# Deformable attention behind an int8 layer: norm, queries and offsets by halves of the tokens, with GpSimd's part and the key guard moved

**Trace summary.** How to read it: one execution, slowest core, us unless ns; L and a number is a source line. 1 busy time by engine, 2 the same in 40 slices (tenths; PEclk the granted TensorE clock), 3 DMA queues, 4 the chain that set the end, 5 groups by cost and what they waited for, 6 DMA issues and landing times.

```text
span 476.7 us, 8639 instructions
## 1 busy us (share of the span) xinstructions
PE 398.6 (84%) x3401; PEld 263.3 (55%) x3401; DVE 364.0 (76%) x803; ACT 247.0 (52%) x424; POOL 109.0 (23%) x95
## 2 busy tenths in 40 slices
PE   3998989999999979784788888899999995868046
PEld 1665656566666657652354556475567763643045
DVE  3899646558445587888779986999899689687985
ACT  3765753333322333551788785865867324434931
POOL 3100000007970010008991544021330134000000
PEclk9999999999999999897999999999999998789659
DMA  7980000000000000062000002000000000000001
GB/s 237 355 288 3 2 1 1 1 0 1 0 1 1 0 3 2 1 244 109 2 1 0 3 1 67 0 2 0 2 1 1 2 0 3 1 0 0 1 0 45
DMA packets 11084, 16.51 MB, mean 35 GB/s; under 512 B 5274, under 2 KB 9764, under 8 KB 10148
## 3 DMA queue, kind: packets, MB, share of 16 engines
q1 hardware_dynamic: 10756, 15.17, 9.1%
q10 hardware_dynamic: 288, 0.79, 0.5%
HBM read 15.43 MB, written 0.52 MB: 33 GB/s over the span
## 4 chain that ended last, share of the span: by engine, by line
PE 50%; DVE 29%; ACT 11%; issue 7%; DMA 1%; POOL 1%; POOLq 0%; DVEq 0%; ACTq 0%
PE ps L808 7%; PE ps L813 7%; PE ps L847 7%; PE ps L2007 4%; PE ps L241 3%; PE ps L1659 2%; DVE arena L613 2%; PE ps L1997 2%; DVE arena L616 2%; PE ps L1645 2%; PE ps L2034 1%; DVE arena L635 1%; DVE stats L251 1%; DMA ctx_fm<-in_ctx_fm 1%; DVE arena L1800 1%
## 5 line engine op out<-in xcount | busy, mean ns | idle before, releaser
L926 DVE SCALAR_TENSOR_TENSOR arena<-ps,cols,arena 128x512 f32<-128x512 f32 x40 | 29.7, 750 | 42.4 <-PE ps L813 38.0
L822 ACT ACTIVATE arena<-ps,cols 128x512 f32<-128x512 f32 x40 | 27.4, 687 | 63.9 <-PE ps L808 63.8
L241 PE MATMUL ps<-const 128*128 128x256 f32 x170 | 43.0, 402 | 7.4 <-ACT arena L2590 4.4
L1800 DVE TENSOR_SCALAR arena<-ps 128x512 f32<-128x512 f32 x56 | 36.6, 684 | 9.2 <-PE ps L1645 5.2
L847 PEld LDWEIGHTS ps<-weights,arena 128*128 128x128 f32 x320 | 38.6, 192 | 8.1 <-issue 8.0
L241 PEld LDWEIGHTS ps<-const 128*128 128x128 f32 x170 | 32.4, 198 | 16.4 <-ACT arena L2590 4.7
L847 PE MATMUL ps<-weights,arena 128*128 128x128 f32 x320 | 39.2, 276 | 0.2 <-DVE x_tm L915 0.2
L813 PE MATMUL ps<-h_fm,weights 128*128 128x512 f32 x80 | 37.7, 593 | 0.7 <-DVE arena L926 0.7
L808 PE MATMUL ps<-h_fm,weights 128*128 128x512 f32 x80 | 37.7, 594 | 0.6 <-ACT h_fm L382 0.6
L1997 PE MATMUL ps<-h_fm,weights 128*128 128x512 f32 x64 | 30.3, 606 | 2.7 <-ACT arena L2375 1.9
L1645 PE MATMUL ps<-l2buf,picks_b 128*128 128x256 bf16 x160 | 26.6, 285 | 5.2 <-DVE arena L1800 3.7
(11 more groups left out here) (391 smaller groups left out, 877.1 us busy)
## 6 DMA issues: line engine op xcount, KB each, us to landing
weights<-in_moe_w SPq DMA_DIRECT2D x2, 2048.0 KB, 10.1
weights<-in_moe_w SPq DMA_DIRECT2D x3, 1280.0 KB
l2buf<-in_picks SPq DMA_DIRECT2D x1, 1664.0 KB, 8.2
rows<-in_rows SPq DMA_DIRECT2D x1, 1024.0 KB, 13.5
x_tm<-in_x SPq DMA_DIRECT2D x2, 256.0 KB, 5.2
ctx_fm<-in_ctx_fm ACTq DMA_DIRECT2D x1, 512.0 KB, 5.9
ctx_tm<-in_ctx SPq DMA_DIRECT2D x1, 512.0 KB, 14.3
mats<-in_mats SPq DMA_DIRECT2D x1, 512.0 KB, 14.7
```

Of the source, the lines that this page charges most:

```text
L241: PE.matmul(ps[:, bank, 0:256], ident, const[:, 0:256], start=True, stop=True)
L822: AC.activation(silu[:, k, :], ps[:, k, :], ACT.Silu, bias=bias_col(0, e, k)).then_inc(silu_ok, 1)
L926: V.scalar_tensor_tensor(out=glu[:, u % 2, k, :], in0=ps[:, 2 + k, :], scalar=bias_col(1, e, k), in1=silu[:, k, :], op0=ALU.add, op1=ALU.m ...
L1800: V.tensor_scalar(hat_rows(u, c), ps[:, m % 3, :], 0.0, 1.0, ALU.max, ALU.min).then_inc(near_ok, 1)
```

**Old kernel.**

| what | value |
|---|---|
| median of 3 runs | 478.88 us |
| the profiled execution's own time | 478.52 us |
| its span | 476.7 us |
| PE (TensorE) busy | 398.6 us, 84% |
| DVE (VectorE) busy | 364.0 us, 76% |
| ACT (ScalarE) busy | 247.0 us, 52% |
| POOL (GpSimd) busy | 109.0 us, 23% |
| granted TensorE clock, 204 to 216 us | 1.00 |
| granted TensorE clock, 216 to 222 us | 0.86 |
| granted TensorE clock, 222 to 228 us | 0.57 |
| PE busy in 216 to 222 us | 0.98 us |
| granted TensorE clock, 234 to 324 us | 1.00 |

**Computes.**

```python
# layer 4, int8 linear: h = norm(x); x = x + y*x_scale*weight_scale + bias
# layer 5, deformable attention: 16 heads, 8 features each, 5 points per query
h = norm(x)                               # 1024 tokens x 128
q = h @ Wq + bq
off = q @ Woff + boff                     # 16 heads x 5 points
pos = (off + reference_point) reduced by each pair's step   # "positions"
k_s, v_s = linear interpolation of keys and values at pos (hat functions, zero outside)
p = softmax(q . k_s / sqrt(8)) over the 5 points
x = x + (sum p * v_s) @ Wo + bo
# layer 7's keys: finite values pass; nan -> 0, inf -> 1e4, -inf -> -1e4
```

**Change tried.** Two objects of the class below, which the kernel already uses elsewhere, take the place of the norm over all tokens. For each half of the tokens the norm, the turn, the queries and the offsets run by themselves; the first half's are woven into layer 4's last vector work. The offsets go to banks 2 and 5 of PSUM, in column halves. GpSimd's positions now wait for the end of VectorE's. ScalarE's load of the table for the exponential goes from ahead of the queries to behind the first copy of positions. The guard of layer 7's keys is cut in three: its first three operations behind the first ten hats, the sum in step 14 and the predicated copy in step 15 of the loop. The third move of positions goes from the start of step 1 to its end. Nine of eleven filler matmuls ahead of the norm are dropped.

```diff
@@ -1248,18 +1248,33 @@
                 dve_link(V.tensor_tensor(low, low, high, ALU.add))
                 dve_link(V.copy_predicated(v, nonf, low))
 
-        def keep_last_keys(act):
-
-            for k in range(2):
+        def keep_last_keys(act, halves):
+
+            for k in halves:
                 act.wait_ge(l3_keys[0], k + 1)
                 AC.activation(k_fm[:, 512 * k:512 * k + 512], ps[:, k, :], ACT.Identity,
                               bias=col("L3_xattn_b_k")).then_inc(l3_keys[1], 1)
 
+        keys_bounded = []
+
+        def bound_last_keys(dve):
+
+            dve.wait_ge(l3_keys[1], 2)
+            nonf = wn[:].rearrange("p c i -> p (c i)")[:, 0:1024].bitcast(I32)
+            V.tensor_scalar(nonf, k_fm[:], 0.0, 0.0, ALU.mult, ALU.not_equal)
+            V.tensor_scalar(h_fm[:], k_fm[:], 0.0, 1e4, ALU.max, ALU.min)
+            keys_bounded.append(dve_mark(V.tensor_scalar(q_fm[:], k_fm[:], 0.0, -1e4, ALU.min, ALU.max)))
+
+        def join_last_keys(dve):
+
+            dve.wait_ge(dve_chain, keys_bounded[0])
+            keys_bounded.append(dve_mark(V.tensor_tensor(h_fm[:], h_fm[:], q_fm[:], ALU.add)))
+
         def guard_last_keys(dve):
 
-            dve.wait_ge(l3_keys[1], 2)
-            guard(k_fm[:], T, (l2buf[:, 5632:6656], l2buf[:, 6656:7680], wn[:].rearrange("p c i -> p (c i)")[:, 0:1024]))
-            keys_guarded.append(chained["dve"])
+            nonf = wn[:].rearrange("p c i -> p (c i)")[:, 0:1024].bitcast(I32)
+            dve.wait_ge(dve_chain, keys_bounded[1])
+            keys_guarded.append(dve_mark(V.copy_predicated(k_fm[:], nonf, h_fm[:])))
 
         def last_values(pe, g):
 
@@ -1309,10 +1324,18 @@
                     dve.wait_ge(y_ps, k + 1)
                     dve_link(V.tensor_tensor(y[:, r], ps[:, 2 + k, :].rearrange("p (j c) -> p j c", j=4),
                                              over(xs[:, r], 2, D), ALU.mult))
+                    if k == 1:
+                        first_norm.factors(dve)
+                        first_norm.apply_on_dve(dve, (0, 1))
                     dve_link(V.tensor_tensor(y[:, r], y[:, r], over(row("L1_ffn_weight_scale"), 1, 4), ALU.mult))
                     dve_link(V.tensor_tensor(x_tm[:, r], x_tm[:, r], y[:, r], ALU.add))
                     all_stats(range(4 * k, 4 * k + 4))
+                    if k == 0:
+                        first_norm.moments(dve)
                 V.sem_inc(x_done, 1)
+                second_norm.moments(dve)
+                second_norm.factors(dve)
+                second_norm.apply_on_dve(dve, (0, 1))
 
             @block.tensor
             def _(pe):
@@ -1347,9 +1370,8 @@
                 for k in range(2):
                     PE.matmul(ps[:, k, :], mat("L3_xattn_W_k"), ctx_fm[:, 512 * k:512 * k + 512],
                               start=True, stop=True).then_inc(l3_keys[0], 1)
-                stay_busy(pe, 8, 4)
-                pe.wait_ge(stat_ready, norm + 1)
-                stay_busy(pe, 3, 4)
+                stay_busy(pe, 2, 4)
+                first_norm.turn(pe, 4)
 
             @block.scalar
             def _(act):
@@ -1360,8 +1382,13 @@
                     act.wait_ge(wT_ps, k + 1)
                     AC.activation(wT[:, c0:c1, :].rearrange("p c k -> p (c k)"), ps[:, bank, 0:P * (c1 - c0)], ACT.Copy)\
                         .then_inc(wT_ok, 1)
-                keep_last_keys(act)
-
+                first_norm.root(act)
+                keep_last_keys(act, (0,))
+                first_norm.apply_on_act(act, (2, 3))
+                keep_last_keys(act, (1,))
+                first_norm.keep_turned(act, 4)
+
+        first_norm, second_norm = HalfNorm(0), HalfNorm(1)
         int8_linear(3)
 
 
@@ -1422,27 +1449,45 @@
 
                 return m + 1 - on_act(m)
 
-            layernorm()
+            OFF_BANKS = (2, 5)
 
             @block.tensor
             def _(pe):
-                for k in range(2):
-                    wait_h_fm(pe, k)
+                def queries(k):
                     PE.matmul(ps[:, 6 + k, :], mat("L2_xattn_Wq"), h_fm[:, 512 * k:512 * k + 512],
                               start=True, stop=True).then_inc(q_ps, 1)
-                pe.wait_ge(q_sb, 2)
-                qv = q_fm[:].rearrange("p (j b q) -> p j b q", j=NT, b=2)
-                for g in range(2):
-                    for b in range(2):
-                        ins = PE.matmul(ps[S * b:S * b + S, 2 + g, :], woff[:, g, :], qv[:, :, b, :], start=True, stop=True)
-                    ins.then_inc(off_ps, 1)
-                pe.wait_ge(l3_keys[1], 2)
-                for j in range(NT):
-                    for b in range(2):
-                        c = (j // 2) * 256 + P * b
-                        ins = PE.matmul(ps[S * (j % 2):S * (j % 2) + S, c // 512, c % 512:c % 512 + P],
-                                        h_fm[:, P * j + S * b:P * j + S * b + S], mat("L2_xattn_Wq"), start=True, stop=True)
-                ins.then_inc(qt_ps, 1)
+
+                def queries_by_rows(k):
+                    pe.wait_ge(l3_keys[1], k + 1)
+                    for j in range(4 * k, 4 * k + 4):
+                        for b in range(2):
+                            c = (j // 2) * 256 + P * b
+                            ins = PE.matmul(ps[S * (j % 2):S * (j % 2) + S, c // 512, c % 512:c % 512 + P],
+                                            h_fm[:, P * j + S * b:P * j + S * b + S], mat("L2_xattn_Wq"),
+                                            start=True, stop=True)
+                    ins.then_inc(qt_ps, 1)
+
+                def offsets(k):
+                    pe.wait_ge(q_sb, k + 1)
+                    if k == 1:
+                        pe.wait_ge(off_sb, 2)
+                    qv = q_fm[:].rearrange("p (j b q) -> p j b q", j=NT, b=2)
+                    for g in range(2):
+                        for b in range(2):
+                            ins = PE.matmul(ps[S * b:S * b + S, OFF_BANKS[g], 256 * k:256 * k + 256], woff[:, g, :],
+                                            qv[:, 4 * k:4 * k + 4, b, :], start=True, stop=True)
+                        ins.then_inc(off_ps, 1)
+
+                first_norm.wait_turned(pe)
+                pe.wait_ge(wT_ok, 3)
+                queries(0)
+                queries_by_rows(0)
+                offsets(0)
+                second_norm.turn(pe, 4)
+                second_norm.wait_turned(pe)
+                queries(1)
+                queries_by_rows(1)
+                offsets(1)
 
 
 
@@ -1498,15 +1543,24 @@
 
             @block.scalar
             def _(act):
-                AC.activation(warm, const[:, C_BIAS1:C_BIAS1 + 1], ACT.Exp)
-                for k in range(2):
+                def keep_queries(k):
                     act.wait_ge(q_ps, k + 1)
                     AC.activation(q_fm[:, 512 * k:512 * k + 512], ps[:, 6 + k, :], ACT.Identity,
                                   bias=col("L2_xattn_bq")).then_inc(q_sb, 1)
-                for g in range(2):
-                    act.wait_ge(off_ps, g + 1)
-                    AC.activation(off[g], ps[:, 2 + g, :], ACT.Identity,
-                                  bias=cols[:, NC_EXP + 4 * NQ + g:NC_EXP + 4 * NQ + g + 1]).then_inc(off_sb, 1)
+
+                def keep_offsets(k):
+                    for g in range(2):
+                        act.wait_ge(off_ps, 2 * k + g + 1)
+                        AC.activation(off[g][:, 256 * k:256 * k + 256], ps[:, OFF_BANKS[g], 256 * k:256 * k + 256], ACT.Identity,
+                                      bias=cols[:, NC_EXP + 4 * NQ + g:NC_EXP + 4 * NQ + g + 1]).then_inc(off_sb, 1)
+
+                keep_queries(0)
+                second_norm.root(act)
+                keep_offsets(0)
+                second_norm.apply_on_act(act, (2, 3))
+                second_norm.keep_turned(act, 4)
+                keep_queries(1)
+                keep_offsets(1)
 
             def positions(eng, E, link, g, pairs, done):
 
@@ -1516,7 +1570,7 @@
                 def jq(v):
                     return v.rearrange("p (j q) -> p j q", q=S)
 
-                eng.wait_ge(off_sb, g + 1)
+                eng.wait_ge(off_sb, 2 * (pairs.start // 4) + g + 1)
                 eng.wait_ge(scales_ok, 2)
                 ref = over(const[:, C_REF:C_REF + S], 1, pairs.stop - pairs.start)
                 sg, iv, st = over(sign[:, pairs], 2, S), over(sinv[:, pairs], 2, S), over(sstep[:, pairs], 2, S)
@@ -1567,6 +1621,7 @@
 
             @block.gpsimd
             def _(pool):
+                pool.wait_ge(parts_ok, 1)
                 positions(pool, G, pool_link, 1, slice(0, 4), parts1_ok)
                 positions(pool, G, pool_link, 0, slice(4, 8), parts1_ok)
                 positions(pool, G, pool_link, 1, slice(4, 8), parts1_ok)
@@ -1579,15 +1634,15 @@
 
             @block.vector
             def _(dve):
-                guard_last_keys(dve)
                 positions(dve, V, dve_link, 0, slice(0, 4), parts_ok)
 
-                dve.wait_ge(qt_ps, 1)
```

(37 more changed lines are left out.)

**Forecast.** One chain, from the last tiles' statistics to the first hats, was taken to bound the kernel, not a busy engine. Gains of 5.4 and 2.2 us less 2.1 given back make 5.5: 478.9 to 473.4 us, range 471.0 to 476.8.

**Effect.** Run time went down by 1.1%.

The changed kernel took 475.29 us, median of five executions (471.51, 475.25, 475.29, 475.42, 475.50), against 478.88 before (five executions, 478.50 to 480.20): a ratio of 0.989, 95% interval 0.9862 to 0.9919. That is 3.6 us less by the medians and 5.3 by the ratio, for the ratio on record is not the quotient of the two medians (0.9925). The forecast was 473.4 us, with a range of 471.0 to 476.8.

A forecast was written before the change was run, and what follows sets the result against it.

The forecast's parts named there:

- The earlier start: Start of VectorE's positions for the first half: near 209.7 us in place of 215.15, 5.4 us earlier with the half norm.
- GpSimd beside VectorE: VectorE's positions: with GpSimd held back they take 5.3 us in place of 7.5, 2.2 us less.
- The costs given back: Table load 0.7 us, third move about 1 us, GpSimd's first block perhaps 0.4 us; 2.1 us taken off the gain.
- The third move at the end of step 1: Loop's step 1: the move of positions at its end stops TensorE for about 1 us.
- The table load behind the first copy of positions: Between the first copy of positions and ScalarE's hats: the load now stands there and costs about 0.7 us.
- GpSimd's blocks coming late: Loop running ahead while GpSimd starts about when it did: its first block is just in time, perhaps 0.4 us lost.
- The key guard's parts: VectorE's idle times: parts of 2.1, then 1.2 and 1.3 us fit into idle times of 2.39 and 2.01 us.
- the sum of 5.5 us: Whole kernel: first hats 7.6 us earlier less 2.1 given back, carried through the full loop, 478.9 to 473.4 us.
- the strongest way to the other side: Queries and first loop steps: low TensorE clock and waits for GpSimd's blocks give 481 us; slower by over 0.5%: 0.04.

**Why the prediction was right, and where its sum was off.**

**The main cause.** The change shortens one chain, from the end of the int8 layer to the first hats of the deformable attention. At full TensorE clock it puts the loop 6.5 us ahead: from the clip of the quantised input to the last attention's first values the kernel before needed 104.0 us, the changed one 97.5 (196.72 to 300.68, and 196.66 to 294.12). The median kept only part of it: 3.6 us in the first measurement (478.88 to 475.29; 5.3 by the ratio on record, 0.989) and 5.5 and 3.0 us in two later ones; over all three 475.4 against 479.9. What is missing goes with TensorE's clock, and the traces show it in two places. One is between the two halves, where the change leaves TensorE idle and drops nine fillers: in a traced execution of 475.45 us this cost 3.2 us. The other is in layers ahead, which the change doesn't touch: an execution of 474.51 us was 2.9 us late there. Eight fillers of about 0.5 us, two behind each turn (transposition) and four behind the first half's offsets, brought the median to 472.58 us (ratio 0.9849, 0.9822 to 0.9875), and all six executions lay within 1.0 us. That the first place holds most of the missing gain is likely by this, but not shown: the changed kernel had no execution beside those six, and the intervals overlap.

**The earlier start, forecast 5.4 us: right.** The forecast put the start of VectorE's positions at 209.7 us; it was 209.81, 5.34 us earlier, and with GpSimd's wait taken out it stood the same distance behind the clip (13.16 us, against 13.15). This half waits no more for the other half's scaling, statistics and norm, nor for the load of the exponential's table; how much each of these gave was not measured apart.

**GpSimd beside VectorE, forecast 2.2 us: right.** The positions took 7.52 us before and 5.29 after. With the wait alone, added to the kernel before, they took 5.30; with the wait taken from the changed kernel, 7.43. So GpSimd's company costs VectorE 2.1 to 2.2 us here. By the medians the wait was worth 2.0 us in the kernel before (480.17 to 478.22) and 1.6 in the changed one (476.31 to 474.68). In the trace of the former only 0.5 us of it was left at the last attention: the clock was 0.50 from 222 to 232 us there, and the first sampling matmuls took 2.36 us in place of 1.28. The Trainium skill, "SBUF — State Buffer", section "SBUF: two separate sides", says that the two engines share one port pair as an exclusive lock, which VectorE takes for an operation in a 2-port mode, or with two inputs in SBUF while GpSimd's operation reads SBUF. The trace agrees as far as it reaches: operations with two SBUF inputs took up to 0.79 or 0.88 us in place of 0.43 beside GpSimd, and one-input operations from SBUF to SBUF 0.61 or 0.72 in place of 0.29, while the hats, which read PSUM, took 0.62 to 0.69 us each with and without it.

**The costs given back, forecast 2.1 us: one right, two not seen, one left out.** These are read from the traces; no run took one of these parts back alone.
- The third move at the end of step 1 cost 1.08 us: the shift of the sampling matmuls fell from 8.04 us (236.33 to 228.29) to 6.96 (240.10 to 233.14) between the two that now have it between them. The forecast had about 1.
- The table load behind the first copy of positions was given 0.7 us and showed nothing net: the first hat came 8.03 us earlier and the last of the first ten ended 8.06 us earlier (229.63 to 221.57). The load did hold ScalarE from 216.40 to 217.68. But the kernel before moved these positions and made these hats at a granted clock of 0.57 (222 to 228 us), behind 6 us with 0.98 us of TensorE work, and the changed kernel at 1.00: the first move's matmuls took 0.50 us in place of 0.80, and the first hat gained 0.46 us more than the end of the positions (8.03 to 7.57). This gain stood in no term of the forecast. It may also have covered the load's cost behind the first hat; no run shows the two apart.
- GpSimd's blocks coming late was given 0.4 us and cost nothing: its first block ended at 227.80 and the third move began at 229.51.
- The key guard's parts were taken to fit into idle times and got no term. Its tail cost at most 0.4 us (6.96 to 6.56 us of shift over the rest of the loop). Its first three operations took 0.79, 1.09 and 1.22 us beside GpSimd, where they took 0.69 each before, 3.1 us in place of the 2.1 that the forecast had against an idle time of 2.39 us; yet the second sampling matmuls kept their lead (7.85 us at the first, 8.04 at the second).

So the sum of 5.5 us was 1 us short of the chain's 6.5 at full clock: 8.03 us at the first hat, less 1.08 and 0.4.

**The clock, which the forecast held back for the slower side: the term that was mis-sized.** The forecast named it as the strongest way to the other side and priced it at 7.6 us above its sum (481 to 473.4), with little chance. (Its own terms, 6 us of matmuls doubled and 3 us of waits on 473.4, add up to 482.4 and not 481.) The measured cost is smaller, and a loss of about its size is common: 13 of 16 executions took 474.4 us or more. In an execution of 475.45 us TensorE was idle 1.95 us ahead of the first turn, and the granted clock was 0.68 from 206 to 210 us and 0.57 from 214 to 218. The 512-column query matmuls took 1.64 and 2.08 us in place of 1.12. Since these short matmuls sit in the chain, the first sampling matmul came 3.2 us later, measured from the clip. The likeliest case was therefore about 475, not 473.4; the forecast should have taken part of this cost into its sum. Its range, 471.0 to 476.8, held the result because it was wide enough for a cost that the sum left out, while the 1 us that the sum was short on the chain made up for part of it: that is luck.

**Why the kernel before doesn't lose it there.** It spends 11 fillers (4.9 us from 204.05) in this wait and then has its matmuls in one set, with idle times of 0.25 and 1.18 us; its clock was 1.00 from 206 to 218 us in both of its traces. Whether the fillers or the single set keep it up was not tried apart. The clock fell after that, while TensorE waited for the positions. From the clip to the first sample the kernel before took 33.65 us in an execution of 478.52 and 33.79 in one of 480.98.

**Whether executions differ by chance.** The Trainium skill, "TensorE: Matmul & The Clock Gate", section "What's actually happening", says that the window in which activity is judged is free-running and isn't reset when a kernel starts. The runs fit that: the same kernel had 471.5 to 471.9 us in 3 of 16 executions and 474.4 to 476.5 in the others, and its traces differ by the granted clock. That the phase of such a window makes the difference was not tried.

**What stays open.** Not all of the spread is from between the halves. One execution of the changed kernel, of 474.51 us, had no loss between the clip and the first sample (25.86 us) but came to the clip 2.9 us later; the granted clock was 0.77 from 46 to 52 us and 0.79 from 98 to 104, where the fastest execution had 1.00. How the 13 slower executions share out between the two places isn't known, for only two of them have a trace, one for each place. Fillers between the halves can't mend the loss ahead, yet none of the six executions with eight fillers took 474 us or more; whether they escaped it by chance, or the session had less of it, isn't known either.

**What to carry to other kernels.**

Splitting a serial stage into halves buys what the second half's chain held up, but it turns one stretch of TensorE work into short matmuls between waits; look at the granted clock there in more than one trace, since the first trace can be of the fastest execution. Put fillers only where they fit: with eight of 0.5 us behind the turns and the offsets the gain over the kernel before was 7.4 us, in a session of its own, in place of 3.0 to 5.5, while a set of sixteen, five of them ahead of a critical transposition, started the positions 2.1 us later and brought its median (gain 4.0 us) only 1.0 us below that of the kernel without them beside it. And when VectorE's chain is critical, hold GpSimd back if its own results aren't due: one wait was worth 1.6 to 2 us.

**What the runs showed of the hardware that was not expected.**

- After the same idle time of 1.95 us TensorE's clock was 0.68 in the next 4 us in one execution, and 1.00 in another in which two fillers followed the transposition.
- A lower clock ahead of the change went with a higher one in it: in the fastest execution the granted clock was 0.74 from 198 to 202 us, the key matmuls took 2.96 us, TensorE was then idle only 0.27 us ahead of the first turn, and the clock was 1.00 behind it. In the execution of 475.45 us the clock was 1.00 from 198 to 206 us, the idle time 1.95 us, and the clock fell behind it. Two more traces of the halves without added fillers are like the fastest: 0.61 and 0.58 from 202 to 206 us, 0.26 and 0.27 us of idle time, and 1.00 from 210 to 218. That is three traces to one; no run set the clock ahead on purpose.
- The granted clock also falls in the layers ahead: two falls (0.77 in 46 to 52 us, 0.79 in 98 to 104) went with 2.9 us, one alone (about 0.8 in 92 to 98) with 1.0 and 1.1.
- The kernel before also spreads, over 478.3 to 481.8 us, with 2.5 us of it in the last layer in the pair of traces at hand.
